# Three instance norms moved into the blocks that clear and load, with smaller clears and a folded affine

**Profiler page.** The page is one execution under the profiler, slowest core; times in us unless marked ns, Lnnn a source line. Parts: engine busy times, 40 slices in busy tenths (PEclk is TensorE's granted clock), DMA queues, the critical chain, the costliest instruction groups (busy, mean ns, idle before and its releaser), DMA issues. The chain is left out here.

```text
span 4131.7 us, 87431 instructions
## 1 busy us (share of the span) xinstructions
PE 3212.2 (78%) x37273; PEld 2362.4 (57%) x37273; DVE 2924.6 (71%) x3681; ACT 1834.3 (44%) x2892; POOL 301.5 (7%) x513
## 2 busy tenths in 40 slices
PE   1478885402555999799979997999799879988997
PEld 1255553001233777477757774777477747766775
DVE  5888885667785778377747774777568657865785
ACT  1244454001001556355635663556356535654564
POOL 0000000000102200120011001100210021002100
PEclk6688887756777999899989998999899989999998
DMA  4000001035002321242123213321331133114311
GB/s 121 1 2 2 2 2 44 5 78 119 6 0 69 78 69 56 41 94 58 49 70 85 66 41 80 79 63 40 65 88 54 36 77 82 52 33 100 80 51 49
DMA packets 149391, 225.98 MB, mean 55 GB/s; under 512 B 118656, under 2 KB 123476, under 8 KB 132530
## 3 DMA queue, kind: packets, MB, share of 16 engines
q1 hardware_dynamic: 133746, 183.74, 17.6%
q0 software_dynamic: 15232, 36.29, 4.0%
HBM read 157.63 MB, written 24.83 MB: 44 GB/s over the span
## 5 line engine op out<-in xcount | busy, mean ns | idle before, releaser
L514 PE MATMUL a_lg_ps<-a_rmat,a_strings 96*128 96x512 f32 x256 | 160.7, 777 | 79.7 <-DVE top_x L593 46.4
L1703 DVE TENSOR_TENSOR e4s_wta<-e4s_hats 128x640 f32<-128x640 f32 x204 | 154.7, 818 | 34.6 <-PE e4s_turn_ps L1501 34.6
L1703 DVE TENSOR_TENSOR e0s_wta<-e0s_hats 128x640 f32<-128x640 f32 x204 | 154.7, 818 | 34.4 <-PE e0s_turn_ps L1501 34.4
L1703 DVE TENSOR_TENSOR e5s_wta<-e5s_hats 128x640 f32<-128x640 f32 x204 | 154.7, 819 | 34.4 <-PE e5s_turn_ps L1501 34.4
L1703 DVE TENSOR_TENSOR e2s_wta<-e2s_hats 128x640 f32<-128x640 f32 x204 | 154.7, 819 | 34.3 <-PE e2s_turn_ps L1501 34.3
L1703 DVE TENSOR_TENSOR e1s_wta<-e1s_hats 128x640 f32<-128x640 f32 x204 | 154.7, 818 | 34.4 <-PE e1s_turn_ps L1501 34.4
L1703 DVE TENSOR_TENSOR e3s_wta<-e3s_hats 128x640 f32<-128x640 f32 x204 | 154.7, 819 | 34.3 <-PE e3s_turn_ps L1501 34.3
L1703 DVE TENSOR_TENSOR e6s_wta<-e6s_hats 128x640 f32<-128x640 f32 x204 | 154.7, 819 | 34.3 <-PE e6s_turn_ps L1501 34.3
L1599 ACT COPY e1s_wsel<-e1s_turn_ps 120x1024 f32<-120x1024 f32 x136 | 135.7, 1018 | 56.9 <-PE e1s_turn_ps L1501 56.9
L1599 ACT COPY e2s_wsel<-e2s_turn_ps 120x1024 f32<-120x1024 f32 x136 | 135.7, 1018 | 56.6 <-PE e2s_turn_ps L1501 56.6
L1599 ACT COPY e0s_wsel<-e0s_turn_ps 120x1024 f32<-120x1024 f32 x136 | 135.7, 1018 | 56.2 <-PE e0s_turn_ps L1501 56.1
(11 more groups left out here) (662 smaller groups left out, 7953.0 us busy)
## 6 DMA issues: line engine op xcount, KB each, us to landing
b_wb<-pixel_weights_scratch SPq DMA_DIRECT2D x36, 512.0 KB
e0s_win<-windows_scratch SPq DMA_DIRECT2D x51, 320.0 KB
e4s_win<-windows_scratch SPq DMA_DIRECT2D x51, 320.0 KB
e1s_win<-windows_scratch SPq DMA_DIRECT2D x51, 320.0 KB
e2s_win<-windows_scratch SPq DMA_DIRECT2D x51, 320.0 KB
e5s_win<-windows_scratch SPq DMA_DIRECT2D x51, 320.0 KB
e6s_win<-windows_scratch SPq DMA_DIRECT2D x51, 320.0 KB
e3s_win<-windows_scratch SPq DMA_DIRECT2D x51, 320.0 KB
```

The source lines that it names most:

```text
L514: pe.matmul(lg_ps[:, e % 2, :], strings[0:96, e * P:(e + 1) * P], rmat[0:96, e * CH:(e + 1) * CH], start=True, stop=True).then_inc(lg_read ...
L1703: step = dve.tensor_tensor(view(to, a * 40, [[WIN, m], [Q, WR], [1, Q]]), view(hat, 0, [[HATS, m], [1, WR], [0, Q]]), view(hat, WR + Q * a ...
```

**Starting point.**

- time, median of 3 runs: 4140.04 us (4137.9 to 4140.67)
- profiled execution, its own time: 4133.46 us
- its span in the trace: 4131.7 us
- mean granted TensorE clock: 0.887 of full speed
- TensorE matmul busy: 3212.2 us (78%)
- VectorE busy: 2924.6 us (71%)
- ScalarE busy: 1834.3 us (44%)
- GpSimd busy: 301.5 us (7%)

**Reference program.**

```python
def _gn(v, G=32, eps=1e-05): ...      # each image and channel: (v - mean) / sqrt(var + eps)

x = x + _L0_conv_ref(_gn(x), ...)     # axial attention
x = x + _L1_conv_ref(_gn(x), ...)     # content-dependent aggregation of 3x3 neighbours, then an MLP
x = x + _L2_conv_ref(_gn(x), ...)     # depthwise convolution whose 5x5 kernels are computed from x
x = x + _L3_conv_ref(_gn(x), ...)     # seven deformable 3x3 convolutions

# inside _L1_conv_ref, a second norm of its (already normalised) input
mu = xg.mean((2, 3, 4), keepdims=True)
var = xg.var((2, 3, 4), keepdims=True)
nx = ((xg - mu) / jnp.sqrt(var + 1e-05)).reshape(B, C, H, W)
norm_x = nx * gn_weight[None, :, None, None] + gn_bias[None, :, None, None]
```

**Modification.** In the aggregation, the dynamic convolution and the deformable stage the norm's instructions move into the block that clears and loads. In the first two that block is also joined with the one that follows. Only the borders of the padded tiles are cleared (`frame`, four small clears for a tile). In the aggregation the first norm writes the flat tile, from which ScalarE copies into the padded tile; the second norm and the group weights become one scale and one shift, applied in one pass. In the dynamic convolution GpSimd's diagonals and VectorE's first tap wait for all loads of the stage; in the deformable stage the block still ends when all loads have landed.

```diff
-def instance_norm(nc, st, x, out, tag=""):
...
+def frame(pool, pad, r0, r1, c0, c1, sem):
+
+    rows, cols = pad.shape[1], pad.shape[2]
+    for part in (pad[:, 0:r0, :], pad[:, r1:rows, :], pad[:, r0:r1, 0:c0], pad[:, r0:r1, c1:cols]):
+        pool.memset(part, 0.0).then_inc(sem, 1)
+
+
+def centre(dve, link, x, out, stats, mv, rstd, ready, root, clear=None):
+
+    for c in range(NCH):
+        link(dve, dve.bn_stats(stats[:, c, :], x[:, c * CH:(c + 1) * CH]))
+    link(dve, dve.bn_aggr(mv[:, :], stats[:, :, :]))
+    dve.tensor_scalar(rstd[:, :], mv[:, 1:2], EPS, None, ALU.add).then_inc(ready, 1)
+    dve.wait_ge(root, 1)
+    link(dve, dve.reciprocal(rstd[:, :], rstd[:, :]))
...
+    if out is not None:
+        xin = x if len(out.shape) == 2 else x.rearrange("p (h w) -> p h w", w=W)
+        return dve.tensor_scalar(out, xin, mv[:, 0:1], rstd[:, 0:1], ALU.subtract, ALU.mult)
+
+
+def root_of(act, rstd, ready, root):
+
+    act.wait_ge(ready, 1)
+    act.activation(rstd[:, :], rstd[:, :], ACT.Sqrt).then_inc(root, 1)
...
@@ aggregation_sums
     with nc.Block() as block:
         @block.gpsimd
         def _(pool):
-            pool.memset(gp[:, :, :], 0.0).then_inc(zero, 1)
-            pool.memset(sums[:, :, :], 0.0).then_inc(zero, 1)
-            pool.wait_ge(zero, 2)
...
-            sp.wait_ge(loads, 16 * 9)
-    instance_norm(nc, st, x[:, :], inner)
...
-            link(dve, dve.tensor_copy(prod[:, 0, :, :], inner))
-    instance_norm(nc, st, flat, normx[:, :], "n")
-    with nc.Block() as block:
-        @block.vector
-        def _(dve):
-            link(dve, dve.tensor_scalar(normx[:, :], normx[:, :], gnw[:, 0:1], gnw[:, 1:2], ALU.mult, ALU.add))
-            dve.tensor_tensor(sq[:, :, :], inner, inner, ALU.mult).then_inc(copied, 1)
+            frame(pool, gp, 1, H + 1, 1, W + 1, zero)
+            frame(pool, sums, 1, H + 1, 1, W + 1, zero)
+
+        @block.vector
+        def _(dve):
+            centre(dve, link, x[:, :], flat, stats, mv, rstd, ready, root).then_inc(centred, 1)
+            dve.wait_ge(centred, 1)
+            dve.tensor_tensor(sq[:, :, :], prod[:, 0, :, :], prod[:, 0, :, :], ALU.mult).then_inc(copied, 1)
+            centre(dve, link, flat, None, nstats, nmv, nrstd, nready, nroot)
+            dve.wait_ge(loads, 16 * 9)
+            link(dve, dve.tensor_tensor(scale[:, 0:1], nrstd[:, :], gnw[:, 0:1], ALU.mult))
+            link(dve, dve.tensor_tensor(scale[:, 1:2], nmv[:, 0:1], scale[:, 0:1], ALU.mult))
+            link(dve, dve.tensor_tensor(scale[:, 2:3], gnw[:, 1:2], scale[:, 1:2], ALU.subtract))
+            link(dve, dve.tensor_scalar(normx[:, :], flat, scale[:, 0:1], scale[:, 2:3], ALU.mult, ALU.add))
...
-            dve.tensor_tensor(diff[:, :, :], inner, diff[:, :, :], ALU.subtract).then_inc(made, 1)
+            dve.tensor_tensor(diff[:, :, :], prod[:, 0, :, :], diff[:, :, :], ALU.subtract).then_inc(made, 1)
+            dve.wait_ge(made, 1)
+            dve.wait_ge(placed, 1)
...
         @block.scalar
         def _(act):
+            root_of(act, rstd, ready, root)
+            act.wait_ge(centred, 1)
+            act.wait_ge(zero, 8)
+            act.copy(inner, prod[:, 0, :, :]).then_inc(placed, 1)
+            root_of(act, nrstd, nready, nroot)
...
         @block.sync
         def _(sp):
+            sp.dma_start(pick[:, :], ins["pick"]).then_inc(loads, 16)
...
@@ dynamic_conv
         with nc.Block() as block:
-            @block.gpsimd
-            def _(pool):
-                for n, t in enumerate([z, *t1, *t2, wk]):
-                    pool.memset(t[:, :, :], 0.0).then_inc(zero, 1)
-                pool.wait_ge(zero, 6)
...
-                sp.wait_ge(zero, 6)
+                sp.wait_ge(zero, 21)
                 for img in range(B):
                     rows = slice(img * C, (img + 1) * C)
                     sp.dma_start(wk[rows, :, rows], ins["wk_t"]).then_inc(loads, 16)
-                    n += 1
-                sp.wait_ge(loads, 16 * n)
-        instance_norm(nc, st, x[:, :], z[:, 2:H + 2, 2:W + 2])
-        with nc.Block() as block:
+
+            @block.scalar
+            def _(act):
+                root_of(act, rstd, ready, root)
...
             @block.gpsimd
             def _(pool):
+                for t, size in ((z, H), (t1[0], S1), (t1[1], S1), (t2[0], S2), (t2[1], S2)):
+                    frame(pool, t, 2, size + 2, 2, size + 2, zero)
+                pool.memset(wk[:, :, :], 0.0).then_inc(zero, 1)
+                pool.wait_ge(loads, 16 * n_loads)
                 for k in range(3):
                     spread_taps(pool, k, wt[:, 0, k, :])
...
+                link(dve, centre(dve, link, x[:, :], z[:, 2:H + 2, 2:W + 2], stats, mv, rstd, ready, root))
                 link(dve, dve.tensor_tensor(pool_t[:, :, :], z[:, 2:H + 2:2, 2:W + 2], z[:, 3:H + 2:2, 2:W + 2], ALU.add))
                 in1 = t1[0][:, 2:S1 + 2, 2:S1 + 2]
                 link(dve, dve.tensor_tensor(in1, pool_t[:, :, 0:W:2], pool_t[:, :, 1:W:2], ALU.add))
                 link(dve, dve.tensor_scalar(in1, in1, 0.25, None, ALU.mult))
+                dve.wait_ge(zero, 21)
+                dve.wait_ge(loads, 16 * n_loads)
                 for k in range(3):
...
@@ deformable
                 @block.vector
                 def _(dve):
-                    dve.wait_ge(loads, 16 * n_loads)
+                    link(dve, centre(dve, link, x[:, :], inner(a), stats, mv, rstd, ready, root))
+
+                @block.scalar
+                def _(act):
+                    root_of(act, rstd, ready, root)
...
                     for p in pad:
-                        pool.memset(p[:, :, :], 0.0).then_inc(zero, 1)
+                        frame(pool, p, 1, H + 1, 1, W + 1, zero)
...
                     sp.wait_ge(loads, 16 * n_loads)
-        instance_norm(nc, st, x[:, :], inner(a))
```

More of the change, by code:

```diff
@@ L90, in for_rows @@
     return bass.AP(ap.tensor, ap.offset, [[0, n]] + [list(d) for d in list(ap.ap)[1:]])
-def instance_norm(nc, st, x, out, tag=""):
-    stats, mv, rstd = st.sb(tag + "gstats", [P, NCH, 6]), st.sb(tag + "gmv", [P, 2]), st.sb(tag + "grstd", [P, 1])
-    link, root = Link(st.sem(tag + "glink")), st.sem(tag + "groot")
-    with nc.Block() as block:
-        ready = st.sem(tag + "gready")
-        @block.vector
-        def _(dve):
[L102 to L115, removed]
+def frame(pool, pad, r0, r1, c0, c1, sem):
[9 more added lines that the diff above has]
+    link(dve, dve.reciprocal(rstd[:, :], rstd[:, :]))
+    if clear is not None:
+        dve.wait_ge(clear[0], clear[1])
+    if out is not None:
[4 more added lines that the diff above has]
+    act.activation(rstd[:, :], rstd[:, :], ACT.Sqrt).then_inc(root, 1)
 G, CG = 8, 4
@@ L758, in aggregation_sums @@
     zero, loads = st.sem("zero"), st.sem("loads")
+    flat = prod[:, 0, :, :].rearrange("p h w -> p (h w)")
+    stats, mv, rstd = st.sb("stats", [P, NCH, 6]), st.sb("mv", [P, 2]), st.sb("rstd", [P, 1])
+    nstats, nmv, nrstd, scale = st.sb("nstats", [P, NCH, 6]), st.sb("nmv", [P, 2]), st.sb("nrstd", [P, 1]), st.sb("scale", [P, 3])
+    copied, made, used, evac, summed, stored, absd, placed = (
+        st.sem(n) for n in ("copied", "made", "used", "evac", "summed", "stored", "absd", "placed"))
+    ready, root, nready, nroot, centred = (st.sem(n) for n in ("ready", "root", "nready", "nroot", "centred"))
+    link = Link(st.sem("link"))
     with nc.Block() as block:
@@ L789, in _ @@
             H2, W2 = H // 2, W // 2
             rows2 = diff[:, 0:H2, :]
-            link(dve, dve.tensor_tensor(rows2, gp[:, 1:H + 1:2, 1:W + 1], gp[:, 2:H + 2:2, 1:W + 1], ALU.add))
+            link(dve, dve.tensor_tensor(rows2, prod[:, 0, 0:H:2, :], prod[:, 0, 1:H:2, :], ALU.add))
             d = dn[:, 1:H2 + 1, 1:W2 + 1]
@@ L823, in _ @@
         def _(pe):
+            pe.wait_ge(loads, 16 * 9)
             pe.wait_ge(copied, 1)
@@ L843, in _ @@
         def _(sp):
+            sp.dma_start(pick[:, :], ins["pick"]).then_inc(loads, 16)
+            for n in range(B):
+                sp.dma_start(gnw[n * C:(n + 1) * C, 0:1], ins["gn_weight"]).then_inc(loads, 16)
+                sp.dma_start(gnw[n * C:(n + 1) * C, 1:2], ins["gn_bias"]).then_inc(loads, 16)
             sp.wait_ge(summed, NCH)
@@ L1064, in dynamic_conv @@
         zero, loads, mean, mm = st.sem("zero"), st.sem("loads"), st.sem("mean"), st.sem("mm")
+        stats, mv, rstd = st.sb("stats", [P, NCH, 6]), st.sb("mv", [P, 2]), st.sb("rstd", [P, 1])
+        ready, root = st.sem("ready"), st.sem("root")
+        n_loads = 1 + 7 * B
         link = Link(st.sem("link"))
         with nc.Block() as block:
-            @block.gpsimd
-            def _(pool):
-                for n, t in enumerate([z, *t1, *t2, wk]):
-                    pool.memset(t[:, :, :], 0.0).then_inc(zero, 1)
-                pool.wait_ge(zero, 6)
             @block.sync
             def _(sp):
-                sp.dma_start(ident[:, :], ins["ident"]).then_inc(loads, 16)
-                n = 1
```

(19 more changed lines are left out.)

**Predicted.** VectorE's normalising of x was taken to bound the three stage starts, all other engines standing still. Gains of 13.9 (aggregation), 17 (dynamic convolution) and 9.7 us (deformable) sum to 40.6: 4140.0 to 4099 us, likely range 4091 to 4110.

**After the run.** New time over old: 0.9897, so faster.

| | before | after |
|---|---|---|
| time, median | 4138.97 us (4135.78 to 4140.67, 4 runs) | 4096.17 us (4092.55 to 4098.43, 4 runs) |
| ratio, with its 95% interval | | 0.9897 (0.988 to 0.9914) |
| profiled execution, its own time | 4133.46 us | 4097.58 us |
| span in the trace | 4131.7 us | 4095.8 us |
| mean granted TensorE clock | 0.887 | 0.891 |

The kernel became 1.0% faster, by 42.8 us by the medians.

What follows compares the result with a forecast made beforehand.

Steps and rivals of the forecast that it cites:

- The premise: At the three changed places other engines wait for VectorE's normalised x, so VectorE's savings move the end one for one.
- Aggregation: Aggregation's start: statistics begin with the block, 8.3 us; copy, group weights' own pass and block ends go, 5.6 us; together 13.9 us.
- Dynamic convolution, start of the first tap: Dynamic convolution's start: norm and pooling fit under the loads; first tap starts at the last load, about 1053.3 instead of 1072.03.
- Dynamic convolution, the diagonals on the taps: Dynamic convolution's first layer: GpSimd's three diagonal tiles (10.41 us) now fall on the taps instead of the pooling, costing 1.7 us.
- upper bound: Slow end of the range, 4110 us: VectorE waits through all 10.41 us of GpSimd's diagonals in the dynamic convolution.
- Deformable stage: Deformable stage's start: the 9.8 us from first statistics to first matmul go under 22.61 us of loads; gain 9.7 us.
- The sum: Whole kernel: 13.9 + 17 + 9.7 = 40.6 us gained, ending at 4099 us.
- The way it could have ended slower: Aggregation's pixel sums: TensorE's clock stays low, 34 us more, diagonals cost 10 us; about 4143 us; chance of slower 0.02.

**Why the prediction was right, and where one term was off.**

The cause of the 1.0% is that VectorE's statistics and norms run while the blocks' clears and loads run, instead of after them, together with passes and barriers taken out of the chain: in the traced executions the three stages' beginnings became 37.6 us shorter. The idle times ahead of the three first statistics fell from 8.91, 18.09 and 22.61 us to 1.05, 0.81 and 1.10 us. With the smaller clears alone, and the norms still behind the loads, the kernel took 0.9993 (0.998 to 1.0006) of the time before; with the rest of the change made and the tiles cleared whole, 0.991 (0.989 to 0.9929), beside 0.9897 (0.988 to 0.9914) for the whole change. So the clears, though they take 20 us out of GpSimd's busy time, are not where the time was. No run separated the overlap from the dropped passes; what each is worth is read from the rows.

- **The premise, that what VectorE saves at a stage's start moves the end one for one, held.** Behind the three beginnings the aggregation changed by 0.2 us, the convolution by nothing, the deformable stage by 0.7 us.
- **Aggregation, forecast 13.9 us, measured 13.5 us.** The step was: the first statistics move up to the block's start, the copy, the second affine pass and three block ends go, three tiny operations come. The first statistics started 1.05 us after the stage before had ended, where about 0.5 us had been assumed; each tiny operation cost 0.2 us from start to start, as assumed. The later start accounts for the missing 0.4 us. Of the 13.5 us, 7.9 are the earlier start and 5.7 the copy, the pass and the block ends that went. ScalarE's new copy (3.62 us) ran beside VectorE's square (4.43 us), as assumed.
- **Dynamic convolution, start of the first tap, forecast 18.7 us earlier, measured 18.4 us.** The step was that norm and pooling fit under the loads: they ended at 1037.6 us, and VectorE waited 3.57 us more for the last of the loads.
- **Dynamic convolution, the diagonals on the taps, forecast 1.7 us, measured 4.0 us. This is the term that was mis-sized.** In the kernel before, GpSimd's three diagonal tiles held up three VectorE operations: the pooling's addition (3.23 us instead of 1.23), its scaling (2.70 instead of 0.69) and the first tap (2.58 instead of 0.81), 5.8 us together. After the change they hold up the first tap (2.70 instead of 0.81) and two later ones (14 taps in 22.34 instead of 18.46 us), again 5.8 us. The collision did not change its size, only its place. The first tap's earlier start already holds the 4.0 us that the pooling no longer loses, so the taps had to be charged with the same 4.0 us more. The forecast put 1.7 us there without a source, about the price of one collision, instead of carrying the three over; its upper bound, VectorE waiting through all 10.41 us of the diagonals, was not reached either. Letting the diagonals start when their own nine loads had landed showed the same exchange in reverse: the layer's taps took 19.3 us instead of 25.1, and norm and pooling 11.46 us instead of 6.72.
- **Deformable stage, forecast 9.7 us, measured 9.7 us.** The step was that the norm, 9.8 us from its first statistics to the first matmul, runs beside the loads; it ended at 1249.4 us, while loads were still being issued at 1259 us, and they still end the block.
- **The sum.** Forecast 40.6 us and 4099 us; measured 42.8 us by the medians (4138.97 to 4096.17), and 37.6 us in the three beginnings of the traced pair of executions. The beginnings fall 3.0 us short of the forecast, 2.3 of them by the mis-sized term. The medians nevertheless lie further apart than the forecast, and that they land so near it is in part luck: the traced execution of before was 5.5 us faster than its median, and that of after 1.4 us slower. Executions scatter by more than these differences (those of the kernel before ranged from 4126 to 4145 us), and the ratio's interval allows gains of 36 to 50 us.
- **The way it could have ended slower** was a TensorE clock that stays low through the aggregation's pixel sums, after a longer idle time of TensorE. That idle time grew from 12.2 to 22.8 us, as forecast, and the 64 matmuls behind it took 30.48 instead of 29.22 us, with a granted clock of 0.89 instead of 0.93 of full speed in the 44 us from their start. They ran at the lower of the clock's two levels, 0.85 us apart, for the first 5.9 us instead of 3.3, and 0.43 us apart from then on. The price was 1.3 us, not 34, and it did not lengthen the aggregation (272.0 us from the pooled rows to x, 272.2 before).

The operations that collided, in the kernel before (the pooling's addition and scaling, then taps that ran undisturbed) and after (the second tap and the third diagonal):

```profile
1065.91 3.23 DVE L1119 TENSOR_TENSOR c_t<-c_pool 128x1024 f32<-128x1024 f32 x1
1069.18 2.70 DVE L1120 TENSOR_SCALAR c_t<-c_t 128x1024 f32<-128x1024 f32 x1
...
1074.64 18.46 DVE L1114 SCALAR_TENSOR_TENSOR c_t<-c_t,c_wt,c_t 128x1024 f32<-128x1024 f32 x14
...
1043.90 3.23 DVE L1126 SCALAR_TENSOR_TENSOR c_t<-c_t,c_wt,c_t 128x1024 f32<-128x1024 f32 x1
...
1046.01 3.30 POOL L1103 TENSOR_TENSOR c_diag<-c_ident,c_wt 128x1280 f32<-128x1280 f32 x1
```

That VectorE and GpSimd hold each other up by nearly whole operations is told by the timeline after. The first diagonal ran from 1041.00 to 1043.32 us; the first tap, started at 1041.16 and 0.81 us long by itself, ended 0.54 us after it. The second diagonal ended 2.2 us after that tap (2.32 us alone), the second tap 1.08 us after that diagonal (1.29 us alone), and so on in turn. The Trainium skill says (SBUF — State Buffer, section "Who interferes with whom") that a VectorE operation with two inputs in SBUF contends with a GpSimd operation that reads SBUF. The trace agrees for the later taps, which have two inputs: 3.23 us for the second tap, against 1.29 us without GpSimd. The same section of the Trainium skill says that a VectorE operation in a mode that uses two ports contends with GpSimd, and that the second to issue is blocked for the whole instruction of the first. The scaling and the first tap have one input tensor, so that only this rule can apply to them; no row names an operation's mode, but both were held up alike, to 2.70 us.

**What to carry to other kernels.**

Where a block ends with loads, look at what the next block needs of them: work that needs only data already in SBUF can run beside the loads, and is worth its whole length as long as it ends before the last load. Find out what ends the block last before making the rest of it cheaper; smaller clears under longer loads left the time here at 0.9993 (0.998 to 1.0006) of what it was. When work is moved, carry its collisions along: what an operation lost beside GpSimd at the old place is freed there and paid again at the new one, so it is summed over both places.

**What the runs showed of the hardware.**

- A clear on GpSimd, which reads nothing, held up a tensor_scalar of VectorE: with whole clears running, the norm's pass of 128x4096 took 4.89 and 5.79 us instead of 2.41 us. The statistics were untouched by the same clears: eight of them took 5.79 us while clears ran throughout, and 5.79 us without any.
- Clearing the border of a 66x66 tile took GpSimd 0.51 us in four operations, the whole tile 3.73 us.
